# A causal attention stage whose head loads and head store move from SyncE's queue to GpSimd's, with prefetch hints on three loops' back branches

## The chip, the cores and the metric

The kernel runs on one core of a Trainium2 chip. The metric is the device time of one execution in microseconds (us). The engines are TensorE (PE; its weight loads are PEld), VectorE (DVE), ScalarE (ACT), GpSimd (POOL) and SyncE (SP). Each has an instruction stream of its own, and they meet only through semaphores. DMAs are issued by one of these streams and carried out by 16 DMA engines.

## The reference, cut to what matters

One hybrid layer: windowed attention, a feed-forward part, causal attention with relative positions, and the feed-forward part again. The change lies in the causal attention, on B = 2 sequences of 2048 tokens with 16 heads of 16 features:

```python
Q, K, V = (proj(Wq), proj(Wk), proj(Wv))
scores = jnp.einsum('bhqd,bhkd->bhqk', Q, K) / SCALE
rel_k = pek[idx]
scores = scores + jnp.einsum('bhqd,qkd->bhqk', Q, rel_k) / SCALE
scores = jnp.where(causal[None, None], scores, -jnp.inf)
attn = jax.nn.softmax(scores, axis=-1)
out = jnp.einsum('bhqk,bhkd->bhqd', attn, V)
out = out + jnp.einsum('bhqk,qkd->bhqd', attn, rel_v)
```

## The kernel before, in words

The kernel is a row of stages: `project_stage`, `window_stage`, `ffn_stage`, `project_stage` again, `causal_stage` and `ffn_stage`. Each ends with a barrier of all engines.

`causal_stage` has 32 heads (two sequences of 16). A turn `t` works on two heads (`HEADS = 2`), so there are 16 turns. A head has 16 units (`UNITS_HEAD`), a unit being the 128 query rows that one pass takes. Every engine walks the same steps `n`, 32 a turn. What belongs to unit `m` is done at step `m + LAGS[...]`, so work of neighbouring units and heads overlaps as in a pipeline: relative scores 6 steps ahead, the exchange through DRAM of the skewed bias and probability rows around it, the far blocks 3 to 6 steps behind, the weighing with V up to 9 behind, and the combined output 12 behind.

Turn 0 and turn 15 are written out. Turns 1 to 14 are one loop, which each engine has for itself: for PE, DVE and ACT it stands in `emit` (L1267, its branch is counted to L1273), for SP at the end of its block (its branch is counted to L1555). The loop is entered without a jump over code and left by falling through, so its closing branch runs 14 times and is taken 13 times.

A head's inputs stand in two buffers each, `qs`, `ks` and `vh`, indexed by the head's place in the turn. `load_rows` fills `qs` by its parts 0 to 2 and `ks` by parts 3 to 5, and `load_v` fills `vh`. The results of a head stand in `oh` and are stored to `att` by `head_over`. SP issues all of them, and besides them, for every pair of units, the four DMAs `store_r`, `load_bias`, `store_p` and `load_w` (80 DMAs a turn in all). SP's order is that of its steps: the next head's `qs` loads come at the step after the last far blocks of the head before, behind a wait for the two PSUM banks in which those stand, then one `ks` load at each of the next three steps; `load_v` waits for the last weighing (`pv_done`), `head_over` for the combined output (`o_done`). PE's first use of new `qs` is the relative-score product (L1755), four steps after the first loads' place. `L1610` is a memset that DVE does only in a head's first two units, 128x256 in the first.

In the causal stage GpSimd makes an identity and two edge tiles at the start and has nothing else to do.

Of the kernel before, what the change touches and what calls it, by code (L numbers as in the profile page):

```python
# [13 lines left out]
B, L, D = 2, 2048, 256  # L14
NTOK = B * L
CK = D // P
H = 16
DH = D // H
# [7 lines left out]
MASKED = -1e30  # L26
# [1166 lines left out]
def causal_stage(nc, name, att, qk, v, pek, pev, bias_rows, prob_rows):  # L1193
# [17 lines left out]
    HEADS = 2  # L1211
    UNITS = HEADS * UNITS_HEAD
    turns = B * H // HEADS
# [52 lines left out]
    def emit(engine, steps):  # L1266


        def turn(t, first, last):
            for n in range(-LEAD if first else 0, UNITS + (TAIL if last else 0)):  # L1270
                steps(t, n, lambda m: (m >= 0 or not first) and (m < UNITS or not last))
        turn(0, True, False)
        with engine.Fori(1, turns - 1) as t:  # L1273
            turn(t, False, False)
        turn(turns - 1, False, True)
# [59 lines left out]
    with Stage(nc, name) as s:  # L1335
# [82 lines left out]
        def _(sp):  # L1418
# [4 lines left out]

            def load_v(k, batch, h):
                sp.dma_start(vh[:, k, :, :], v[batch, h, :, :, :]).then_inc(v_loaded[k], 16)

            def load_rows(part, k, batch, h):

                a, (n, copies, left, right) = part // 3, STACK_RUNS[part % 3]
                sp.dma_start((qs, ks)[a][n * DH:(n + copies) * DH, k, :],  # L1430
                             stack_rows(qk, a, (left, right)[a], copies, h, 1, batch, 0, L)[:, 0, :])\
                    .then_inc((q_loaded, k_loaded)[a][k], 16)

            for part in range(6):
                load_rows(part, 0, 0, 0)
            sp.wait_ge(setup, 5)
# [4 lines left out]
            for edge, at in ((edge0, 0), (edge1, NEAR)):  # L1441
                for u in range(2):
                    sp.dma_start(bias_rows[:, :, u, at:at + P].rearrange("s p c -> p s c"),
                                 edge[:, None, :].to_broadcast([P, PAIR_SLOTS, P])).then_inc(edges_stored, 16)
            load_v(0, 0, 0)
            for part in range(6):
                load_rows(part, 1, 0, 1)
            load_v(1, 0, 1)
            sp.wait_ge(edges_stored, 16 * 4)

            def turn(t, first, last):
# [10 lines left out]
                nxt = None if last else sp.snap(t + 1)  # L1462
                if not last:
                    batch_n, head_n = sp.snap(nxt // (H // HEADS)), sp.snap((nxt % (H // HEADS)) * HEADS)
                batch, head = sp.snap(t // (H // HEADS)), sp.snap((t % (H // HEADS)) * HEADS)

# [39 lines left out]
                todo = {"store_r": store_r, "load_bias": load_bias, "store_p": store_p, "load_w": load_w}  # L1506

                def head_over(m):

                    k = (m // UNITS_HEAD) % HEADS  # L1510
                    prev = m < 0
                    wait_both((o_done[k], head_groups[0 if prev else 1]))
                    sp.sem_inc(passed, 1)
                    bb, hh = (batch_p, head_p) if prev else (batch, head)
                    sp.dma_start(att_v[bb, :, :, hh + k, :], oh[:, k, :, :]).then_inc(head_stored[k], 16)

                head_groups = {0: sp.snap(t * GPH), 1: sp.snap(t * GPH + GPH)}
                if not first:
                    batch_p = sp.snap((t - 1) // (H // HEADS))
                    head_p = sp.snap(((t - 1) % (H // HEADS)) * HEADS)  # L1520
                for n in range(-LEAD if first else 0, UNITS + (TAIL + 3 if last else 0)):
                    for what, step in (("load_bias", "shift"), ("store_r", "relate"), ("load_w", "load"), ("store_p", "store")):
                        j = pair_at(n, step, lambda m: (m >= 0 or not first) and (m < UNITS or not last))
                        if j is not None:
                            todo[what](j)
                    m = n - LAGS["combine"] - 2
# [4 lines left out]
                    for part in range(4):  # L1531
                        m = n - LAGS["far"] - 4 - part
                        if m % UNITS_HEAD == UNITS_HEAD - 1 and ((0 <= m < UNITS and not last) or (m < 0 and not first)):
                            prev = m < 0
                            k = HEADS - 1 if prev else m // UNITS_HEAD
                            if part == 0:
# [4 lines left out]
                                wait_both(*over)  # L1541
                                sp.sem_inc(passed, 1)
                            for x in ((0, 1, 2), (3,), (4,), (5,))[part]:
# [3 lines left out]
                    if m % UNITS_HEAD == UNITS_HEAD - 1 and ((0 <= m < UNITS and not last) or (m < 0 and not first)):  # L1547
                        prev = m < 0
                        k = HEADS - 1 if prev else m // UNITS_HEAD
                        wait_both((pv_done[k], head_groups[0 if prev else 1]))  # L1550
                        sp.sem_inc(passed, 1)
# [9 lines left out]
        @block.gpsimd  # L1561
        def _(pool):
            make_identity(nc, pool, ident, zeroed, ident_ready)
            nc.gpsimd.memset(edge0[:, :], 0.0).then_inc(edges_set, 1)
            nc.gpsimd.memset(edge1[:, :], MASKED).then_inc(edges_set, 1)

# [375 lines left out]
```

## Time and profile before

| | |
|---|---|
| median of 3 runs | 2805.5 us (2804.93 to 2810.59) |
| the profiled execution | 2819.41 us, of which the span from first to last instruction is 2817.6 us |
| mean granted TensorE clock | 0.946 of full speed |
| causal stage | about 926 to 2456 us of the span |
| PE, DVE, ACT, POOL busy | 89%, 62%, 56%, 4% of the span |

The profiled execution is 13.9 us over the median of the plain runs. Times in rows are from the start of its span. "SPq" and "POOLq" are the sequencers that wait, branch and issue DMAs, and they are not counted as busy.

### The profile page before, as it was taken

What the parts mean: (1) busy time and instruction counts of PE and PEld (TensorE: products, weight loads), DVE (VectorE), ACT (ScalarE), POOL (GpSimd) and SP (SyncE); (2) the same over time, 40 slices, a digit from 0 to 9 for tenths busy, and PEclk for the clock granted to TensorE, in tenths of its full rate; (3) what the DMA queues carried; (4) which work ended last, traced back from release to release, by engine and by line L of the source; (5) the groups of instructions that cost most, each with busy time, mean ns of one, the idle gap of its engine ahead of it and who ended that gap; (6) DMA issues with size and microseconds to landing.
All of it is one profiled execution on the core that took longest, in us unless ns stands there. A gap on an engine that the chain in (4) does not pass through costs nothing. (4 is left out here: it accounts for less than half of the span.)

```text
span 2817.6 us, 55887 instructions
## 1 busy us (share of the span) xinstructions
PE 2505.6 (89%) x17253; PEld 1414.1 (50%) x17316; DVE 1756.6 (62%) x5647; ACT 1569.3 (56%) x3230; POOL 105.8 (4%) x110
## 2 busy tenths in 40 slices
PE   7578787999969499999998999999999999789998
PEld 4355454666645244444444444444444444357766
DVE  6476676222237488877887788778777888522221
ACT  3355454333324377777776776777677777523322
POOL 2300000000013000000000000000000000000000
PEclk9888888999989699999999999999999999989999
DMA  6676764411037698888978897878887989541100
GB/s 184 184 137 132 129 123 84 131 46 45 23 98 199 193 273 263 247 240 238 270 234 241 236 267 235 247 232 267 232 247 239 268 238 268 150 122 46 44 17 15
DMA packets 472955, 498.84 MB, mean 177 GB/s; under 512 B 115972, under 2 KB 432824, under 8 KB 472760
## 3 DMA queue, kind: packets, MB, share of 16 engines
q1 hardware_dynamic: 472760, 496.64, 64.0%
q8 instruction: 74, 1.21, 0.2%
q14 instruction: 121, 0.99, 0.1%
HBM read 276.27 MB, written 220.21 MB: 176 GB/s over the span
## 5 line engine op out<-in xcount | busy, mean ns | idle before, releaser
L1598 DVE TENSOR_REDUCE ca_top<-ca_ps 128x1 f32<-128x512 f32 (+3 forms) x896 | 501.3, 583 | 79.4 <-PE ca_ps L1779 76.7
L1714 ACT ACTIVATE ca_pt<-ca_ps 128x512 f32<-128x512 f32 (+3 forms) x896 | 432.4, 522 | 109.3 <-PE ca_ps L1810 100.4
L1779 PE MATMUL ca_ps<-ca_ks,ca_qs 96*128 96x512 bf16 (+3 forms) x1408 | 413.2, 337 | 25.4 <-DVE ca_top L1598 13.6
L1850 PE MATMUL ca_ps_o<-ca_pt,ca_vh 128*17 128x512 f32 (+3 forms) x2560 | 371.0, 554 | 3.4
L1725 ACT ACTIVATE ca_p<-ca_p,ca_negtop 128x384 f32<-128x384 f32 (+2 forms) x512 | 306.8, 599 | 31.1 <-DVE ca_negtop L1619 30.3
L1810 PE MATMUL ca_ps<-ca_qs,ca_ks 99*128 99x512 bf16 (+3 forms) x896 | 269.7, 349 | 38.1 <-DVE ca_pt L1392 37.6
L1614 DVE CUSTOM_DVE_ANT_0 ca_p<-ca_ps,ca_bias 128x384 f32<-128x384 f32 (+2 forms) x512 | 270.3, 528 | 22.5 <-issue 22.1
L1788 PE MATMUL ca_ps<-ca_ident,ca_p 128*128 128x128 f32 x1440 | 250.1, 280 | 19.9 <-ACT ca_p L1725 11.3
L1686 ACT ACTIVATE ca_r_sb<-ca_ps 128x512 f32<-128x512 f32 x256 | 152.9, 599 | 122.2 <-PE ca_ps L1755 120.3
L1686 ACT ACTIVATE ca_wt<-ca_ps 128x512 f32<-128x512 f32 x192 | 114.7, 597 | 186.2 <-PE ca_ps L1766 181.9
L1766 PEld LDWEIGHTS ca_ps<-ca_ident,ca_w 128*128 128x128 f32 x1024 | 110.0, 141 | 188.0 <-issue 183.6
L1779 PEld LDWEIGHTS ca_ps<-ca_ks,ca_qs 96*128 96x128 bf16 x1408 | 135.5, 98 | 131.9 <-DVE ca_top L1598 27.8
L1392 DVE COPY ca_pt<-ca_ps 128x384 f32<-128x384 f32 (+2 forms) x256 | 129.2, 505 | 113.7 <-issue 55.9
L1788 PEld LDWEIGHTS ca_ps<-ca_ident,ca_p 128*128 128x128 f32 x1440 | 172.9, 144 | 45.8 <-issue 24.6
L1766 PE MATMUL ca_ps<-ca_ident,ca_w 128*128 128x128 f32 x1024 | 166.5, 285 | 2.8 <-DMA ca_w<-prob_rows 2.7
L1850 PE MATMUL ca_ps_o<-ca_wt,ca_pev_d 128*17 128x512 f32 x512 | 142.6, 595 | 0.0
L1076 ACT ACTIVATE wa_pt<-wa_ps_p 128x512 f32<-128x512 f32 x128 | 76.4, 597 | 111.6 <-PE wa_ps_p L1128 111.6
L1027 DVE TENSOR_REDUCE wa_top<-wa_ps_s 128x4 f32<-128x512 f32 x128 | 88.5, 691 | 66.8 <-PE wa_ps_s L1117 63.3
L1810 PEld LDWEIGHTS ca_ps<-ca_qs,ca_ks 99*128 99x128 bf16 x896 | 84.2, 100 | 90.0 <-DVE ca_pt L1392 41.2
L1686 ACT ACTIVATE ca_pt<-ca_ps 128x384 f32<-128x384 f32 x256 | 126.9, 496 | 0.2
L1755 PEld LDWEIGHTS ca_ps<-ca_pek_s,ca_qs 96*128 96x128 bf16 x512 | 38.1, 99 | 157.5 <-issue 142.2
L770 PE MATMUL fb_ps_h<-fb_xt,fb_sw 128*128 128x512 f32 x256 | 116.0, 603 | 0.9 <-DVE fb_xt L605 0.9
(212 smaller groups left out, 3818.8 us busy)
## 6 DMA issues: line engine op xcount, KB each, us to landing
ca_bias<-bias_rows SPq DMA_DIRECT2D x256, 384.0 KB, 4.3
prob_rows<-ca_p SPq DMA_DIRECT2D x256, 384.0 KB, 4.3
bias_rows<-ca_r_sb SPq DMA_DIRECT2D x256, 256.0 KB, 3.6
ca_w<-prob_rows SPq DMA_DIRECT2D x256, 256.0 KB, 3.9
qk_a<-pa_parts SPq DMA_DIRECT2D x32, 384.0 KB, 2.6
qk_b<-pb_parts SPq DMA_DIRECT2D x32, 384.0 KB, 2.7
wa_vh<-v_a SPq DMA_DIRECT2D x16, 544.0 KB, 16.0
wa_ks<-qk_a SPq DMA_DIRECT2D x8, 864.0 KB, 14.6
```

The source lines that it names most:

```text
L770: last = nc.tensor.matmul(ps_h[:, 2 * (c % 2) + n, :], w[:, ck, c * P:(c + 1) * P], xt[:, k, ck, :], start=ck == 0, stop=ck == CK - 1)
L1392: copy(pt[:, b0:b0 + blocks, (i % 4) * P:(i % 4 + 1) * P], ps[:, bank, 0:blocks * P].rearrange("p (b q) -> p b q", q=P))\
L1598: nc.vector.tensor_reduce(top[:, m % 2, c:c + 1], ps[:, bank, 0:far[c][1]], AX.X, ALU.max)\
L1614: nc.vector.tensor_tensor_reduce(out=p[:, sl, NEAR - keys:NEAR], in0=ps[:, bank, 0:keys], in1=bias[:, sl, NEAR - keys:NEAR], scale=1.0, sc ...
L1686: return nc.scalar.activation(out, in_, ACT.Copy)
L1714: nc.scalar.activation(pt[:, PT_AT[g % GPH] + b, q0:GROUP], ps[:, bank, q0:GROUP], ACT.Exp)\
L1725: nc.scalar.activation(row, row, ACT.Exp, bias=negtop[:, sl:sl + 1]).then_inc(expd[sl], 1)
L1766: last = nc.tensor.transpose(ps[:, bank, u * MAX_REL + c * P:u * MAX_REL + (c + 1) * P], w[:, j % PAIR_SLOTS, u, c * P:(c + 1) * P], ident ...
L1779: nc.tensor.matmul(ps[:, bank, 0:keys], qs[0:STACK, k, i * P:(i + 1) * P], ks[0:STACK, k, k0:k0 + keys], start=True, stop=True).then_inc(b ...
L1788: last = nc.tensor.transpose(ps[:, bank, b * P:(b + 1) * P], p[:, m % SLOTS, (3 - blocks + b) * P:(4 - blocks + b) * P], ident[:, :])
L1810: nc.tensor.matmul(ps[:, bank, q0:GROUP], ks[:, k, b * P:(b + 1) * P], qs[:, k, gi * GROUP + q0:(gi + 1) * GROUP], start=True, stop=True). ...
L1850: done = nc.tensor.matmul(ps_o[ct * CT:ct * CT + DV, q0:GROUP], left, right[:, q0:GROUP], start=n < tiles, stop=n >= len(parts) - tiles, s ...
```

## The change

The two kinds of edit are independent. First, `load_rows`, `load_v` and `head_over`, with their waits, leave SP's stream and stand in GpSimd's, which gets a turn loop of its own. GpSimd's stream holds nothing else in this stage, so the steps between these DMAs no longer pace them. The waits ahead of them are the same. The last wait of the stage for `head_stored` goes with them. At the start all 14 loads for the first two heads stand together behind GpSimd's memsets, where SP had put 7 of them behind the setup DMAs. Second, the turn loops of PE, DVE, ACT and GpSimd carry a hint: one more instruction at the head of the body that names the loop's closing branch and its target. SP's loop has none.

```diff
@@ emit
-        with engine.Fori(1, turns - 1) as t:
+        with nc.Fori(1, turns - 1, engines=[engine.engine], hint_back_edge=True) as t:
             turn(t, False, False)
@@ block.sync
-            def load_v(k, batch, h):
-                sp.dma_start(vh[:, k, :, :], v[batch, h, :, :, :]).then_inc(v_loaded[k], 16)
-            def load_rows(part, k, batch, h):
...
-            for part in range(6):
-                load_rows(part, 0, 0, 0)
             sp.wait_ge(setup, 5)
...
-            load_v(0, 0, 0)
-            for part in range(6):
-                load_rows(part, 1, 0, 1)
-            load_v(1, 0, 1)
             sp.wait_ge(edges_stored, 16 * 4)
...
-                def head_over(m):
...
-                    sp.dma_start(att_v[bb, :, :, hh + k, :], oh[:, k, :, :]).then_inc(head_stored[k], 16)
+            with sp.Fori(1, turns - 1) as t:
+                turn(t, False, False)
@@ block.gpsimd
+            def load_v(k, batch, h):
+                pool.dma_start(vh[:, k, :, :], v[batch, h, :, :, :]).then_inc(v_loaded[k], 16)
+            def load_rows(part, k, batch, h):
...
+                pool.dma_start((qs, ks)[a][n * DH:(n + copies) * DH, k, :],
+                             stack_rows(qk, a, (left, right)[a], copies, h, 1, batch, 0, L)[:, 0, :])\
+                    .then_inc((q_loaded, k_loaded)[a][k], 16)
+            for k in range(HEADS):
+                for part in range(6):
+                    load_rows(part, k, 0, k)
+                load_v(k, 0, k)
...
+                    pool.dma_start(att_v[bb, :, :, hh + k, :], oh[:, k, :, :]).then_inc(head_stored[k], 16)
...
                             for x in ((0, 1, 2), (3,), (4,), (5,))[part]:
                                 load_rows(x, k, *((batch, head + k) if prev else (batch_n, head_n + k)))
...
             turn(0, True, False)
-            with sp.Fori(1, turns - 1) as t:
+            with nc.Fori(1, turns - 1, engines=[pool.engine], hint_back_edge=True) as t:
                 turn(t, False, False)
             turn(turns - 1, False, True)
             for k in range(HEADS):
-                sp.wait_ge(head_stored[k], 16 * turns)
+                pool.wait_ge(head_stored[k], 16 * turns)
```

VectorE at the head of its turn loop, before (L1273 is the loop's, "ISA" at L1273 the counter's register work, L1392 a copy out of PSUM into `pt`):

```order
L1273 UNCONDITIONAL_BRANCH
L1273 ISA
L1390 ISA
L1392 COPY ca_pt<-ca_ps 128x3x128
L1606 REGISTER_ALU
```

And VectorE at the same place in the changed kernel:

```order
L1273 UNCONDITIONAL_BRANCH
L1273 BRANCH_PREFETCH_HINT
L1273 ISA
L1390 ISA
L1392 COPY ca_pt<-ca_ps 128x3x128
```

One instruction came in ahead of the body; what follows is the same, and PE's and ACT's loops begin alike.

SyncE in its turn loop before, where the first of the turn's two head loads stands (L1503, L1493, L1483 and L1473 are the exchange DMAs, L1430 `load_rows`):

```order
L1473 DMA bias_rows<-ca_r_sb 256x1x256
L1430 ISA x2
L1430 DMA ca_qs<-qk_b 48x2048
L1430 DMA ca_qs<-qk_b 32x2048
L1430 DMA ca_qs<-qk_b 16x2048
L1503 DMA ca_w<-prob_rows 128x2x256
L1493 DMA prob_rows<-ca_p 128x768
L1430 ISA
L1430 DMA ca_ks<-qk_b 48x2048
L1483 DMA ca_bias<-bias_rows 128x2x384
```

GpSimd in its turn loop in the changed kernel, for the same head (L1510 is `load_rows`, L1505 `load_v`, L1538 the store in `head_over`):

```order
L1510 ISA x2
L1510 DMA ca_qs<-qk_b 48x2048
L1510 DMA ca_qs<-qk_b 32x2048
L1510 DMA ca_qs<-qk_b 16x2048
L1510 ISA
L1510 DMA ca_ks<-qk_b 48x2048
L1510 ISA
L1510 DMA ca_ks<-qk_b 32x2048
L1510 ISA
L1510 DMA ca_ks<-qk_b 16x2048
```

The three `qs` loads and the three `ks` loads of a head now stand one behind another, with no exchange DMA between them and no wait after the first.

## Rows read from the trace of the kernel before

**Rows 1.** The page: the span.

```profile
span 2817.6 us, 55887 instructions
```

**Rows 2.** Windows: stretch, its us, busy us by engine (instructions), clock, DMA share, GB/s.

```profile
926.00:2456.00 1530.00, 1404.95 (x9378) 681.14 (x9378) 1211.91 (x4362) 1080.81 (x2241) 0.58 (x3) 0.96 0.83 243
```

**Rows 3.** Waits of PE and DVE, 1035 to 2345 us: total us, times, longest.

```profile
PE ca_ps L1810 <- DVE ca_pt L1392: 37.6, 13, 4.4
...
DVE ca_pt L1392 <- issue: 55.9, 13, 5.8
```

**Rows 4.** DVE's and ACT's loop instructions: ns min/median/max, first and last start.

```profile
L1273 DVEq COMPARE_BRANCH  x14: 55/63/68, 1122.8 to 2346.3; - x14
L1273 DVEq FUSED_REGOPS  x13: 74/74/80, 1126.8 to 2256.8; - x13
...
L1273 ACTq COMPARE_BRANCH  x14: 40/45/45, 1120.6 to 2344.1; - x14
L1273 ACTq FUSED_REGOPS  x13: 50/50/56, 1120.8 to 2251.4; - x13
```

**Rows 5.** DMA queues that load code, 1215 to 1225.5 us: packets, MB, share.

```profile
q14 instruction: 4, 0.03, 1.6%
```

**Rows 6.** Timeline, DVE, first unit of a head: start us, us, instruction.

```profile
1035.57 0.27 DVE L1610 MEMSET ca_p<- 128x256 f32 x1
...
1079.61 0.27 DVE L1610 MEMSET ca_p<- 128x256 f32 x1
...
1127.57 0.27 DVE L1610 MEMSET ca_p<- 128x256 f32 x1
...
2303.11 0.27 DVE L1610 MEMSET ca_p<- 128x256 f32 x1
...
2347.06 0.27 DVE L1610 MEMSET ca_p<- 128x256 f32 x1
```

**Rows 7.** Timeline, DVE and PE, behind a back branch, then at a head without one.

```profile
1220.96 0.56 DVE L1392 COPY ca_pt<-ca_ps 128x384 f32<-128x384 f32 x1 [4.31 <-issue]
...
1221.58 0.34 PE L1810 MATMUL ca_ps<-ca_qs,ca_ks 99*128 99x384 bf16 x1 [2.91 <-DVE ca_pt L1392]
...
1224.03 1.91 PE L1850 MATMUL ca_ps_o<-ca_pt,ca_vh 128*17 128x512 f32 x8
...
1270.24 1.05 PE L1850 MATMUL ca_ps_o<-ca_pt,ca_vh 128*17 128x512 f32 x8
```

**Rows 8.** Windows, behind a back branch and at the same steps without one.

```profile
1222.30:1229.20 6.90, 6.13 (x27) 2.11 (x31) 4.26 (x17) 2.82 (x8) 0.00 (x0) 0.51 0.27 89
1268.00:1274.90 6.90, 6.90 (x53) 3.21 (x50) 5.32 (x24) 5.41 (x12) 0.00 (x0) 1.00 0.90 273
```

**Rows 9.** Timeline: last far blocks, `qs` loads, their landing, their first use.

```profile
1237.07 0.49 PE L1810 MATMUL ca_ps<-ca_qs,ca_ks 99*128 99x384 bf16 x3
...
1240.54 1.29 SPq L1430 DMA_DIRECT2D ca_qs<-qk_b  x3
...
1248.08 0.38 PE L1755 MATMUL ca_ps<-ca_pek_s,ca_qs 96*128 96x256 bf16 x2
...
DMA to landing us min/median/max: 3.0/3.1/3.3
```

**Rows 10.** The stage's start: SP's timeline, and the edge DMAs' us to landing.

```profile
937.53 2.51 SPq L1443 DMA_DIRECT2D bias_rows<-ca_edge  x4
...
944.65 0.61 SPq L1473 DMA_DIRECT2D bias_rows<-ca_r_sb  x1
...
bias_rows<-ca_edge SPq DMA_DIRECT2D x4, 256.0 KB, 3.0
```

**Rows 11.** The head stores of SP: issue ns, landing us, and the last wait.

```profile
L1515 SPq DMA_DIRECT2D att<-ca_oh x32: 378/389/2618, 1027.7 to 2452.2; - x32
...
DMA to landing us min/median/max: 3.0/5.1/6.3
...
SPq L1559 <- DMA att<-ca_oh: 2.6, 1, 2.6
```

More of the change, by code:

```diff
@@ L1422, in _ @@
             sp.dma_start(pev0[:, :], bass.AP(pev.tensor, pev.offset, [[0, P], [1, DH]])).then_inc(c_loaded, 16)
-            def load_v(k, batch, h):
-                sp.dma_start(vh[:, k, :, :], v[batch, h, :, :, :]).then_inc(v_loaded[k], 16)
-            def load_rows(part, k, batch, h):
[L1429 to L1432, printed above, removed]
-            for part in range(6):
-                load_rows(part, 0, 0, 0)
             sp.wait_ge(setup, 5)
@@ L1460, in wait_both @@
                         sp.wait_ge(what, value)
[L1462 to L1465, printed above, removed]
                 def store_r(j):
@@ L1506, in turn @@
                 todo = {"store_r": store_r, "load_bias": load_bias, "store_p": store_p, "load_w": load_w}
-                def head_over(m):
[L1510 to L1514, printed above, removed]
-                    sp.dma_start(att_v[bb, :, :, hh + k, :], oh[:, k, :, :]).then_inc(head_stored[k], 16)
[L1517 to L1520, printed above, removed]
                 for n in range(-LEAD if first else 0, UNITS + (TAIL + 3 if last else 0)):
@@ L1525, in turn, with _, wait_both, head_over @@
                             todo[what](j)
+            turn(0, True, False)
+            with sp.Fori(1, turns - 1) as t:
+                turn(t, False, False)
+            turn(turns - 1, False, True)
+        @block.gpsimd
+        def _(pool):
+            make_identity(nc, pool, ident, zeroed, ident_ready)
+            nc.gpsimd.memset(edge0[:, :], 0.0).then_inc(edges_set, 1)
+            nc.gpsimd.memset(edge1[:, :], MASKED).then_inc(edges_set, 1)
+            def load_v(k, batch, h):
+                pool.dma_start(vh[:, k, :, :], v[batch, h, :, :, :]).then_inc(v_loaded[k], 16)
+            def load_rows(part, k, batch, h):
+                a, (n, copies, left, right) = part // 3, STACK_RUNS[part % 3]
+                pool.dma_start((qs, ks)[a][n * DH:(n + copies) * DH, k, :],
[5 more added lines that the diff above has]
+                load_v(k, 0, k)
+            def turn(t, first, last):
+                nxt = None if last else pool.snap(t + 1)
+                if not last:
+                    batch_n, head_n = pool.snap(nxt // (H // HEADS)), pool.snap((nxt % (H // HEADS)) * HEADS)
+                batch, head = pool.snap(t // (H // HEADS)), pool.snap((t % (H // HEADS)) * HEADS)
+                def wait_both(*pairs):
+                    values = [v if isinstance(v, int) else pool.to_reg(v) for _, v in pairs]
+                    for (what, _), value in zip(pairs, values):
+                        pool.wait_ge(what, value)
+                def head_over(m):
+                    k = (m // UNITS_HEAD) % HEADS
+                    prev = m < 0
+                    wait_both((o_done[k], head_groups[0 if prev else 1]))
+                    pool.sem_inc(passed, 1)
+                    bb, hh = (batch_p, head_p) if prev else (batch, head)
+                    pool.dma_start(att_v[bb, :, :, hh + k, :], oh[:, k, :, :]).then_inc(head_stored[k], 16)
+                head_groups = {0: pool.snap(t * GPH), 1: pool.snap(t * GPH + GPH)}
+                if not first:
+                    batch_p = pool.snap((t - 1) // (H // HEADS))
+                    head_p = pool.snap(((t - 1) % (H // HEADS)) * HEADS)
+                for n in range(0, UNITS + (TAIL + 3 if last else 0)):
@@ L1541, in turn @@
                                 wait_both(*over)
-                                sp.sem_inc(passed, 1)
+                                pool.sem_inc(passed, 1)
                             for x in ((0, 1, 2), (3,), (4,), (5,))[part]:
@@ L1550, in turn @@
                         wait_both((pv_done[k], head_groups[0 if prev else 1]))
-                        sp.sem_inc(passed, 1)
+                        pool.sem_inc(passed, 1)
                         load_v(k, *((batch, head + k) if prev else (batch_n, head_n + k)))
             turn(0, True, False)
-            with sp.Fori(1, turns - 1) as t:
+            with nc.Fori(1, turns - 1, engines=[pool.engine], hint_back_edge=True) as t:
                 turn(t, False, False)
@@ L1558, in _ @@
             for k in range(HEADS):
-                sp.wait_ge(head_stored[k], 16 * turns)
[L1561 to L1565, printed above, removed]
+                pool.wait_ge(head_stored[k], 16 * turns)
         @block.vector
```

## The prediction

> **What bounds the kernel now.** I read the span [rows 1], then the windows by stage, then the waits of each engine inside the causal stage, and last the timeline around what those waits pointed to. The causal stage is 1530 of the 2817.6 us, and in it PE is busy for 1404.95 us, 92%, against 1211.91 of DVE and 1080.81 of ACT [rows 2]. PE sets the pace, so a microsecond counts where PE stands still or runs slowly. The change can touch nothing outside this stage.
>
> In the loop, the waits view gives PE one large wait: 13 times, 37.6 us in all, before L1810, for a copy by DVE. DVE's own row in the same view says that this copy (L1392) came late for no reason but "issue", also 13 times, 55.9 us in all, 4.3 us each [rows 3]. Thirteen is the number of taken back branches. DVE's loop instructions confirm the place: its branch stands at 1122.8 and the next instruction, the loop counter's, at 1126.8. ACT makes the same jump from 1120.6 to 1120.8 [rows 4]. So DVE's code, and not ACT's, is missing after the jump, and the queue that loads code shows 4 packets in the ten microseconds around the branch [rows 5].
>
> What one such stall costs can be read without a model, because a turn has two heads with the same work and only one of them begins behind the branch. DVE's memset L1610 marks the first unit of each. From the first head of turn 1 to its second, 1035.57 to 1079.61, are 44.04 us, and from the second head of turn 14 to the first of turn 15, where the branch falls through, 2303.11 to 2347.06, are 43.95 us [rows 6]. Neither holds a stall, so an undisturbed turn is 88.0 us. The 14 turns of the loop, 1035.57 to 2347.06, took 1311.5 us [rows 6] where 14 x 88.0 is 1231.9. The 13 taken branches cost **79.6 us, 6.1 each**.
>
> Of the 6.1, PE's wait is 37.6 / 13 = 2.9. PE covers the other 1.4 us of DVE's 4.3 from what stands ready. The rest comes behind the wait: the same eight matmuls L1850 take 1.91 us there and 1.05 us at the next head, which no branch precedes [rows 7]. The granted clock in the 6.9 us from 1222.3 is 0.51 of full speed, the lower of the two levels (1.2 GHz, not 2.4), and PE starts 27 matmuls; at the same steps of the other head it is 1.00 and 53 [rows 8]. Half of 6.9 is 3.4, and 2.9 + 3.4 is about the 6.1 found. Before the clock fell, PE had stood for 2.9 us. So most of the price is a clock that falls behind the gap, and it goes if the gap goes.
>
> **The change part by part.**
>
> *The hint on DVE's loop.* It adds one sequencer instruction per turn, of the size of the loop's others (55 to 80 ns [rows 4]), under DVE's idle time (20% of the stage by [rows 2]). Its effect is in no row of before. Bounds: nothing, if the code is fetched no sooner, and 79.6 us, if it is there at the jump as ACT's is. The hint stands at the head of the body, a whole turn (88 us) before its branch, while DVE's silence, the load included, is 4.3 us, so I take the upper end, less an allowance of 0.5 us per branch (6.5 us) for the code behind the first piece, which must still follow: -79.6 + 6.5 = **-73.1**. What is late next once the stall is gone is nothing new: the undisturbed heads show PE at 6.90 of 6.90 us with the DMA engines at 0.90 [rows 8], and that pace is already the 88.0.
>
> The Trainium skill, "Runtime: NRT & Kernel Launch", section "Instruction fetch mechanics", says that an engine other than PE holds 512 instructions in two blocks, PE 2048, and that a taken branch out of that window waits for a fetch. By that rule DVE stalls and the three others need no hint; the trace agrees for DVE (4.3 us) and ACT (0.2 us from branch to next instruction).
>
> *The hints on PE, ACT and GpSimd.* ACT jumps in 0.2 us already [rows 4], and PE has no wait of its own at the branch [rows 3]. Nothing to gain, one small instruction per turn each: 13 x 0.06 = 0.8 us if none of it were hidden. I take 0.
>
> *SP's relief in the loop.* SP loses 16 DMAs a turn of 80. Neither PE nor DVE shows a wait for the exchange DMAs in [rows 3], so a sooner exchange gives nothing: 0. If it had cover that I do not see, the bound is again the 88.0 us turn, which it reached with SP's load in place.
>
> *GpSimd's `qs` loads.* These are what PE meets first. For the head in [rows 9], PE starts the last three far blocks at 1237.07 and they end at 1237.56. SP issues three loads from 1240.54, 0.43 us each; the last starts at about 1241.4 and lands 3.1 us later, at 1244.5. PE uses it at 1248.08. So SP leaves 3.6 us of slack. GpSimd has nothing ahead of its wait and can start at 1237.6, 10.5 us before the use. What a load costs on GpSimd no row shows. From below it is SP's 0.43 us, from above the longest issue of a head store, 2.6 us [rows 11]. Even at 2.6 the last of three lands at 1237.6 + 7.8 + 3.1 = 1248.5, 0.4 us late. At 1 to 1.5 us, nearer to the ordinary issue, it is hidden by 3 us or more. I take 0, with the bound 30 heads x 0.4 = 12 us. The `ks` and `vh` loads are used later still, and the head store has a whole turn until `oh` is written again.
>
> *Start of the stage.* SP no longer issues eight loads between its edge DMAs, which end at 937.53 + 2.51 = 940.04, and its first exchange store at 944.65. That store still has to wait for the edges to land, 3.0 us after the last issue, so for 943.0 [rows 10]. Gain up to 1.6 us; I take **-1.5**. GpSimd's own start is early enough, since PE cannot begin before the setup chain of SP.
>
> *End of the stage.* The barrier waits for the last head store, 2.6 us on SP's queue [rows 11]. That store lands in 3.0 us alone and 5.1 in the median of the loop, up to 6.3 [rows 11]. From GpSimd I take the longest, 3 us more: **+3**, between 0 and 10.
>
> **The sum.** -73.1 - 1.5 + 3 = -71.6. Against the profiled execution's own time, 2819.4 us, that is 2747.8; it stands 13.9 us above the median of the plain runs, and so the prediction is 2805.5 - 71.6 = **2734 us**.
>
> **The rivals.**
>
> *The hint shortens the stall only.* It may act only when the last piece of the body is reached, a moment before the branch. Then perhaps half of the 4.3 us stays, 2.1; PE covers 1.4 of it and waits for 0.7. The clock may or may not fall: 0.7 to 0.7 + 3.2 = 3.9 us per branch, so 13 x 2.2 to 5.4 saved, 28 to 70 us, times of 2737 to 2779, middle 2758. For it speaks that DVE's buffer must already drop code to hold the body; against it, that the hint stands where it does.
>
> *The hint does nothing.* Then only the start and end change: 2805.5 - 1.5 + 3 = 2807 us. It would show as 13 waits of 4.3 us again.
>
> *The hints hurt where no code is missing.* If a hint makes PE or ACT load again what they hold, each microsecond per turn on PE costs 13 us; at 2 us, 2734 + 26 = 2760. The rows of before cannot exclude it.
>
> *GpSimd issues too slowly, and the kernel ends slower.* With p us per load the last `qs` row lands 3p + 3.1 after the gate, and lateness is 3p + 3.1 - 10.5, 30 times. It eats the whole gain of 71.6 when lateness is 2.4 us, p = 3.3; at p = 4 the time is 2734 + 30 x 4.6 = 2872 us. Against it: 3.3 us is above the longest issue in [rows 11], the head store's. For it: GpSimd has issued no DMA in this kernel, and DVE is 79% busy beside it.
>
> The Trainium skill, "SBUF — State Buffer", in its box on VectorE blocking DMAs, speaks for this rival: a DMA from GpSimd's queue is prepared by GpSimd's own cores, and one of 620 ns took 3100 ns beside a VectorE copy that held the port they share. By its 3.1 us the last load would land 1.9 us late and the time, as an estimate from that page, would be 2734 + 57 = 2791 us. No run of before shows a DMA from this queue.
>
> *The transfers gang up.* Six loads of a head now leave together and could delay the exchange. The 88.0 us turn already holds a DMA share of 0.90 [rows 8], so there is little room, but the exchange runs steps ahead of its use; I count this in the forecast's own range.
>
> **How the numbers follow.** The forecast (stall gone) has 0.50, its own range 2719 to 2748: allowance 0 to 1.5 us per branch, start and end by their bounds. The shortened stall has 0.20, no effect 0.14, GpSimd too slow 0.10 (half of that still faster than before), harm by the other hints 0.06 (half of it still faster). Faster by over 0.2% (5.6 us, about what a measurement of this kernel can tell from no change): 0.50 + 0.20 + 0.05 + 0.03 = 0.78. Within 0.2%, 2799.9 to 2811.1: most of "no effect", 0.10. Slower: 0.04 + 0.05 + 0.03 = 0.12. The range reaches from 2718 through the shortened stall and the milder forms of the two harmful cases up to 2804, where part of "no effect" lies inside.
>
> **What the profile after would show.** If right: no wait of DVE for "issue" before L1392's copy, 44 us from L1610 to L1610 in both heads of every turn, a granted clock of 1.00 through the loop, and a loop some 73 us shorter. If the stall is only shortened: 13 such waits of about 2 us. If GpSimd is late: PE waits before L1755 for `ca_qs`, 30 times. The forecast would be wrong above all if a back branch without its code costs the same with the hint, or if PE's or ACT's jump grows.

## The result, and the profile after

The changed kernel takes 2776.5 us, median of 4 runs (2770.7 to 2779.4), where the kernel before takes 2805.2 (2804.9 to 2810.6): a ratio of 0.9891, 95% interval 0.987 to 0.9911. That is 28.8 us less. I had forecast 71.6 less, 2734 us. The profiled execution took 2777.4 us, within a microsecond of its median.

The page, and the waits from 1033 to 2298 us (engine, tile and line, then what was waited for; total us, times, longest). Lines 1273 to 1427 of the file stand where they did; L1810 of before is L1823 here, L1610 is L1623, L1850 is L1863, L1779 is L1792 and L1766 is L1779.

```profile
span 2775.8 us, 56032 instructions
```

```profile
DVE ca_pt L1392 <- issue: 27.0, 14, 2.9
...
PE ca_ps L1823 <- DVE ca_pt L1392: 8.3, 10, 1.5
```

These answer to [rows 3]. DVE's silence behind the branch is still there, but 1.9 us each and not 4.3, and PE's wait for it fell from 37.6 to 8.3 us.

DVE's loop instructions (ns, first and last start): the hint is what the diff says, and it stands first in the body, a whole turn before the branch it speaks of.

```profile
L1273 DVEq BRANCH_PREFETCH_HINT  x14: 39/39/56, 1032.7 to 2209.9; - x14
...
L1273 DVEq COMPARE_BRANCH  x14: 61/68/80, 1120.8 to 2298.0; - x14
```

The first unit of turn 1, of turn 15 and of turn 15's second head (start us, us):

```profile
1033.60 0.27 DVE L1623 MEMSET ca_p<- 128x256 f32 x1
...
2298.76 0.27 DVE L1623 MEMSET ca_p<- 128x256 f32 x1
...
2347.08 0.27 DVE L1623 MEMSET ca_p<- 128x256 f32 x1
```

The loop takes 2298.8 - 1033.6 = 1265.2 us, and was 1311.5 by [rows 6]. But the head behind it takes 2347.1 - 2298.8 = 48.3 us, where [rows 6] has 44 for each head without a stall.

Two of the 13 branches, DVE and PE, from the timeline. First the one at 1120.8 us, then the one at 1304.2:

```profile
1123.82 0.56 DVE L1392 COPY ca_pt<-ca_ps 128x384 f32<-128x384 f32 x1 [2.95 <-issue]
...
1124.43 0.34 PE L1823 MATMUL ca_ps<-ca_qs,ca_ks 99*128 99x384 bf16 x1 [1.54 <-DVE ca_pt L1392]
...
1126.89 1.91 PE L1863 MATMUL ca_ps_o<-ca_pt,ca_vh 128*17 128x512 f32 x8
```

```profile
1305.82 0.56 DVE L1392 COPY ca_pt<-ca_ps 128x384 f32<-128x384 f32 x1 [1.52 <-issue]
1306.43 0.34 PE L1823 MATMUL ca_ps<-ca_qs,ca_ks 99*128 99x384 bf16 x1
...
1308.55 1.05 PE L1863 MATMUL ca_ps_o<-ca_pt,ca_vh 128*17 128x512 f32 x8
```

At the first, PE waits 1.54 us and its clock falls (eight matmuls in 1.91 us). At the second DVE is silent for 1.52 us, PE has work that covers it, and the clock stays (1.05 us). In the trace's clock record the clock fell behind all 13 branches before, for 71.7 us in all, and behind 5 after, for 20.5 us.

The head behind the loop, from the timeline, ACT, PE and DVE. Two engines are silent that were not silent there before:

```profile
2325.59 0.28 ACT L1727 ACTIVATE ca_pt<-ca_ps 128x128 f32<-128x128 f32 x1 [1.68 <-issue]
...
2326.53 0.39 PE L1823 MATMUL ca_ps<-ca_qs,ca_ks 99*128 99x512 bf16 x1 [1.75 <-ACT ca_qs L1699]
...
2330.53 0.69 DVE L1401 COPY ca_wt<-ca_ps 128x512 f32<-128x512 f32 x1 [1.97 <-issue]
```

GpSimd's DMAs (ns min/median/max of one, first and last start):

```profile
L1510 POOL DMA_DIRECT2D ca_qs<-qk_b x96: 488/507/730, 927.3 to 2314.7; - x96
...
DMA to landing us min/median/max: 2.8/3.2/7.2
```

```profile
L1538 POOL DMA_DIRECT2D att<-ca_oh x32: 1152/1197/1207, 1019.5 to 2409.5; - x32
```

A `qs` load costs GpSimd half a microsecond (SP's took 0.37 in the median, 0.43 in the three of [rows 9]), and no wait of PE for `ca_qs` loads appears. The end, GpSimd's last store and the next stage's first instruction:

```profile
2409.51 1.15 POOL L1538 DMA_DIRECT2D att<-ca_oh  x1 [31.50 <-issue]
2416.01 0.20 POOL L99 MEMSET fb_ident<- 128x128 f32 x1 [5.35 <-POOLq L63]
```

That is 6.5 us. SP's last store at 2452.2 [rows 11] was followed by the next stage 4.3 us later, at 2456.5.

### The profile page after: what moved, and what is told of

It is laid out like the page before. It is cut to its first block and busy times, and to the rows that moved or that the text cites. A ratio compares the mean times of both kernels' runs of the same rounds, so it can differ in the third digit from the quotient of the medians.

```text
span 2775.8 us, 56032 instructions
## 1 busy us (share of the span) xinstructions
PE 2483.8 (89%) x17253; PEld 1406.6 (51%) x17316; DVE 1756.3 (63%) x5647; ACT 1571.6 (57%) x3230; POOL 259.5 (9%) x366
## 5 line engine op out<-in xcount | busy, mean ns | idle before, releaser
L1792 PE MATMUL ca_ps<-ca_ks,ca_qs 96*128 96x512 bf16 (+3 forms) x1408 | 412.5, 336 | 26.0 <-DVE ca_top L1611 13.9
L1863 PE MATMUL ca_ps_o<-ca_pt,ca_vh 128*17 128x512 f32 (+3 forms) x2560 | 362.8, 540 | 3.1
L1823 PE MATMUL ca_ps<-ca_qs,ca_ks 99*128 99x512 bf16 (+3 forms) x896 | 265.4, 343 | 11.6 <-DVE ca_pt L1392 8.3
L1779 PEld LDWEIGHTS ca_ps<-ca_ident,ca_w 128*128 128x128 f32 x1024 | 110.3, 141 | 187.9 <-issue 183.3
L1792 PEld LDWEIGHTS ca_ps<-ca_ks,ca_qs 96*128 96x128 bf16 x1408 | 135.2, 98 | 133.0 <-DVE ca_top L1611 28.3
L1392 DVE COPY ca_pt<-ca_ps 128x384 f32<-128x384 f32 (+2 forms) x256 | 129.3, 505 | 71.4 <-PE ca_ps L1801 42.1
L1779 PE MATMUL ca_ps<-ca_ident,ca_w 128*128 128x128 f32 x1024 | 167.1, 286 | 3.6 <-DMA ca_w<-prob_rows 3.6
L1863 PE MATMUL ca_ps_o<-ca_wt,ca_pev_d 128*17 128x512 f32 x512 | 142.4, 594 | 0.0
L1510 POOL DMA_DIRECT2D ca_qs<-qk_b x96 | 48.7, 512 | 878.1 <-PE ca_ps L1823 878.1
L1117 PE MATMUL wa_ps_s<-wa_ks,wa_qs 96*64 96x128 bf16 x1024 | 57.0, 237 | 75.1 <-DMA wa_ks<-qk_a 53.8
```

Of the source, the lines that this page charges most:

```text
L1392: copy(pt[:, b0:b0 + blocks, (i % 4) * P:(i % 4 + 1) * P], ps[:, bank, 0:blocks * P].rearrange("p (b q) -> p b q", q=P))\
L1779: last = nc.tensor.transpose(ps[:, bank, u * MAX_REL + c * P:u * MAX_REL + (c + 1) * P], w[:, j % PAIR_SLOTS, u, c * P:(c + 1) * P], ident ...
L1792: nc.tensor.matmul(ps[:, bank, 0:keys], qs[0:STACK, k, i * P:(i + 1) * P], ks[0:STACK, k, k0:k0 + keys], start=True, stop=True).then_inc(b ...
L1823: nc.tensor.matmul(ps[:, bank, q0:GROUP], ks[:, k, b * P:(b + 1) * P], qs[:, k, gi * GROUP + q0:(gi + 1) * GROUP], start=True, stop=True). ...
L1863: done = nc.tensor.matmul(ps_o[ct * CT:ct * CT + DV, q0:GROUP], left, right[:, q0:GROUP], start=n < tiles, stop=n >= len(parts) - tiles, s ...
```

## The experiments

Two quantities are compared below. **The gap** is the time from the end of DVE's taken branch to the start of its next instruction that is no sequencer's, mean of the 13. **The loop** is the time from turn 1's first memset to turn 15's, undisturbed 14 x 88.0 = 1232 us. Both come from one profile of each kernel, and two profiles of the kernel before differ by 10 us in the loop (1311.5 and 1301.1) and by 0.6 us in the gap (4.31 and 3.74). A **piece** is a stretch of 128 instructions of DVE's code, which is fetched as one packet of 8192 bytes. The medians of before in the three comparisons were 2811.8, 2806.2 and 2809.7 us, so kernels are compared by their ratios to it.

**The hints alone.** The kernel before with the hint on PE, DVE and ACT; SP keeps all DMAs.

```
-        with engine.Fori(1, turns - 1) as t:
+        with nc.Fori(1, turns - 1, engines=[engine.engine], hint_back_edge=True) as t:
```

> The kernel before with the hints on the loops of PE, DVE and ACT alone; SP keeps the head loads and the store. Late-hint theory: the gain comes from the hint alone, DVE's silence at the back branch falls from 4.3 to about 2 us as in the changed kernel (27.0 us in 14 waits), and the time is 2770 to 2785 us. Rival, the gain comes from SP's relief: the waits stay at 4.3 us and the time is within 0.3% of the kernel before. Rival, GpSimd's DMAs are what keeps the stall at 2 us: it falls under 1 us here and the time is 2735 to 2750 us.

Measured: 2789.6 us, ratio 0.992 (0.99 to 0.9939). That is 4.6 us above the expected range, with a median of before 6.6 us above that of the result. Gap 2.28 us, loop 1274.0, 10 falls of the clock. Its waits, 1033 to 2290 us:

```profile
DVE ca_pt L1392 <- issue: 29.9, 14, 3.1
...
PE ca_ps L1810 <- DVE ca_pt L1392: 11.5, 12, 1.6
```

So the hint by itself leaves 2.3 us of the gap: the shortfall is here and not in GpSimd's part.

**The move alone.** The changed kernel with plain loops: `nc.Fori(..., hint_back_edge=True)` is `engine.Fori(1, turns - 1)` and `pool.Fori(1, turns - 1)` again.

> The changed kernel without any hint: loads and store from GpSimd, plain loops. Late-hint theory: 13 waits of 4.3 us as before, start 1 to 3 us earlier, end 2 to 3 us later, time 2800 to 2810 us. Rival, SP's relief matters: 2780 us or less.

Measured: 2802.5 us, ratio 0.996 (0.9945 to 0.9976). Gap 3.35 us, loop 1294.5.

```profile
DVE ca_pt L1392 <- issue: 43.4, 13, 6.0
...
PE ca_ps L1823 <- DVE ca_pt L1392: 25.1, 13, 4.6
```

The time is in the expected range, but not by the expected way: the move, which I had priced at nothing in the loop, shortens the gap too. The two ratios multiply to 0.988, which is the whole change (0.9891).

**The move and the hint on DVE alone.**

```
+        with nc.Fori(1, turns - 1, engines=[engine.engine],
+                     hint_back_edge=engine.engine == mybir.EngineType.DVE) as t:
...
+            with pool.Fori(1, turns - 1) as t:
```

> The changed kernel with the hint on DVE's loop alone, none on PE, ACT and GpSimd. If the hints of PE and ACT do nothing in the loop and leave the code behind the loop unfetched at its end, the 13 waits of about 2 us stay, ACT's wait for issue of 1.7 us in turn 15 is gone, turn 15's first head takes 44 us instead of 48.3, and the time is 3 to 5 us under the changed kernel: about 2772. Rival, ACT's or PE's hint carries part of the gain: the time is longer than the changed kernel's.

Measured: 2783.0 us, ratio 0.9897 (0.9875 to 0.9919), the same as the whole change: the hints on PE, ACT and GpSimd are worth nothing. Gap 2.13 us, loop 1268.0, 7 falls of the clock. The expectation missed behind the loop, where the head took 47.7 us and not 44, and so the kernel is not 3 to 5 us faster. Its waits from 2299 to 2350 us:

```profile
DVE ca_wt L1401 <- issue: 2.9, 1, 2.9
PE ca_ps L1792 <- DVE ca_wt L1401: 2.6, 1, 2.6
```

ACT has no such wait now. So DVE and ACT each stall once behind the loop when they are hinted, and not when they aren't (DVE's wait there is 0.3 us in the second profile of before). PE's wait for "issue" there is 0.7 us at most, and GpSimd shows none.

**All hints, and DVE's body placed at the start of a piece of code.** The rest is the changed kernel. `head_slot` fills up with no-ops until the body's first instruction has this place in its piece of 128.

```
+        with nc.Fori(1, turns - 1, engines=[engine.engine], hint_back_edge=True,
+                     head_slot={engine.engine: 0} if engine.engine == mybir.EngineType.DVE else None) as t:
```

> The changed kernel with DVE's loop head placed on the first instruction of a code block, everything else as it was. The body then covers four pieces of 128 instructions instead of five, and its branch stands some 37 instructions behind the start of the last piece instead of fewer than 8. Late-hint theory: the load of the target starts some 8 us before the branch, DVE's silence falls under 0.5 us, the clock stays up, and the loop's turns take 88 us: 2735 to 2748 us. Rival, a hinted jump out of the buffer has a fixed price of 2 us wherever it stands: 2770 to 2780 us, as the changed kernel.

Measured: 2750.9 us, ratio 0.9775 (0.9757 to 0.9793). Gap 0.49 us, loop 1236.6, no fall of the clock in it, and no packet of the code queue from 1130 to 2250 us. DVE's body of 421 instructions now lies in four pieces, not five. Behind the loop the price is the highest of all, a head of 51.2 us (waits, 2271 to 2330 us):

```profile
DVE ca_p L1628 <- issue: 5.0, 1, 5.0
...
ACT ca_pt L1728 <- issue: 2.1, 1, 2.1
```

**The placement without hints, and without the move.** The kernel before with `head_slot` 0 on DVE and no hint.

> The kernel before, with one thing changed: DVE's loop body is placed so that it begins at the start of a piece of code (128 instructions); nothing is moved to GpSimd and there is no hint. The body of some 420 instructions then lies in four pieces instead of five. Theory A (the gap at the branch is nothing but the load of the piece that holds the loop's first instruction, and four pieces are held at once): no packet of the instruction queue in the loop, DVE's gap from branch to next instruction falls from 4.3 to under 0.5 us, no fall of the clock, and the loop takes about 1237 us as it did with this placement and the hint, not 1311; with no hint the first head behind the loop takes 44 to 46 us, not 51. Median about 2805 - 75 = 2730 to 2745 us. Rival B (the hint was needed too, the placement alone leaves the load): loop above 1270 us and a median above 2765. Rival C (the cost behind the loop is the placement's and not the hint's): the loop as in A, but the first head behind it still takes 49 us or more.

Measured: 2801.1 us, ratio 0.9983 (0.9971 to 0.9995). My theory fell: gap 3.50 us, loop 1295.4, and 13 falls of the clock. Its waits, and its code packets from 1130 to 2250 us (packets, MB, share):

```profile
DVE ca_pt L1392 <- issue: 46.2, 14, 4.5
...
PE ca_ps L1810 <- DVE ca_pt L1392: 27.1, 13, 3.1
```

```profile
q14 instruction: 60, 0.49, 0.1%
```

Five packets a turn for a body of four pieces. Relative to a branch they start at about +1.3, +5.0, +30, +58 and, before the next branch, -7.5 us. At the last three starts DVE is 0 to 11 instructions past place 128, 256 or 384 of its body: on entering a piece it fetches the next. The last is the one to see. DVE enters its fourth piece, the body's last 36 instructions, 9.4 us before the branch, and the packet that follows can only be the piece behind the loop, a fifth. It takes the place of the first, for a packet has to come again after the branch. With the hint there is no packet at all, so four pieces stay. Placement and hint give their gain only together.

**The same with the move.** The kernel of the move alone, with `head_slot` 0 on DVE and no hint.

> The kernel after without any hint, with DVE's loop body placed at the start of a piece. Theory A: the same loop as in the placement with hints (about 1237 us, no packet of the instruction queue), and a first head behind the loop of 44 to 46 us where the hints gave 51: median about 5 us under the 2751 measured with hints, 2741 to 2748 us. Against the placement without the move it tells what the move is worth when no code load stands at the branch: by the theory that the move helped only by letting the code load through sooner, nothing in the loop, and about +1 us (start -1.5, end +2.2): equal within 0.2%. Rival: the move has a worth of its own in the loop (the 8 to 9 us by which the move alone was faster): then this kernel is 0.3% faster than the placement alone.

Measured: 2794.8 us, ratio 0.997 (0.9958 to 0.9982), gap 3.11 us, loop 1288.1. Theory A fell here for the same reason. Beside the kernel before it, the move again shortens the gap, from 3.50 us.

```profile
DVE ca_pt L1393 <- issue: 40.3, 13, 3.5
```

**The head store alone on GpSimd.** No hint, no placement; SP keeps the loads.

```
...
+                    pool.dma_start(att_v[bb, :, :, hh + k, :], oh[:, k, :, :]).then_inc(head_stored[k], 16)
...
```

> The kernel before with only the head store issued from GpSimd; the loads stay with SP, no hint. Near the branch the head store and the qs loads both stand on SP's queue ahead of the bias load. Theory A (what shortened the gap from 4.3 to 3.35 us in the kernel that only moves work is that the 2048-packet store and the loads no longer push the transfers onto the code load; the head store is the larger of the two): gap 3.4 to 3.8 us, loop 1295 to 1303 us, median about 2797 to 2801 us. Rival B (the moved loads do it): gap 4.1 us or more, loop within 3 us of 1311, median 2805 to 2808, as only the end of the stage changes, by +2.2.

Measured: 2800.3 us, ratio 0.9985 (0.9973 to 0.9997). Gap 3.21 us and loop 1290.7, more than was expected of it:

```profile
DVE ca_pt L1392 <- issue: 41.6, 13, 4.0
...
PE ca_ps L1833 <- DVE ca_pt L1392: 23.3, 13, 2.6
```

**The loads alone on GpSimd.** The counterpart: `load_rows` and `load_v` move, the head store stays with SP. No hint.

```
...
+                pool.dma_start((qs, ks)[a][n * DH:(n + copies) * DH, k, :],
...
```

> The kernel before with only the loads of qs, ks and v issued from GpSimd; the head store stays with SP, no hint, no placement. Moving the store alone gave a gap of 3.2 us and a loop of 1290.7 us, as much as moving both (3.35 and 1294.5). Theory A (the head store's 2048 packets beside the code load are what the move takes away): gap at the branch 3.8 to 4.4 us and a loop as long as before's ordinary one, 1296 to 1303 us or more; the first turn 99 to 100 us instead of 102; median 2802 to 2806 us. Rival B (any relief of SP that lets the bias load leave early does it, and the two parts do not add): gap 3.1 to 3.4, loop 1290 to 1295, median 2793 to 2799 us.

Measured: 2806.0 us, ratio 0.999 (0.9976 to 1.0004). Gap 3.73 us, loop 1302.1:

```profile
DVE ca_pt L1392 <- issue: 48.3, 13, 4.7
...
PE ca_ps L1823 <- DVE ca_pt L1392: 30.0, 13, 3.3
```

By these profiles the 14 loads a turn that leave SP do nothing in the loop, and the 2 head stores do all of it. The plain runs do not tell the two kernels apart (0.9985 and 0.999, with overlapping intervals). But the gap is 3.50 us or more in all four unhinted profiles with the store on SP (4.31, 3.73, 3.50, and 3.74 in the profile that follows) and 3.35 or less in all three with it on GpSimd (3.35, 3.21, 3.11). The first turn is shorter with the loads moved, 99.2 us against 102.4.

**The kernel before once more.**

> The kernel before, unchanged, profiled a second time. The first profile's own time, 2819.4 us, lies above each of the 25 plain runs of before in the last comparison (2798.7 to 2813.7), while the profiles of the other kernels lie within 8 us of their medians. Theory A (part of the 79.6 us that I read as the price of 13 branches belonged to that one execution, whose clock fell for 71.4 us in the loop): this profile has a span near 2803, a loop of 1296 to 1303 us and falls of the clock of 47 to 60 us, so that a branch costs 4.9 to 5.5 us and not 6.1. Rival B (the price was read rightly, and profile and plain runs differ elsewhere): loop within 3 us of 1311.5 again.

Measured: 2807.5 us, one run, a span of 2805.8, gap 3.74 us. Its waits, and its memsets at the loop's two ends:

```profile
DVE ca_pt L1392 <- issue: 48.5, 13, 5.4
...
PE ca_ps L1810 <- DVE ca_pt L1392: 30.2, 13, 4.0
```

```profile
1036.48 0.27 DVE L1610 MEMSET ca_p<- 128x256 f32 x1
...
2337.55 0.27 DVE L1610 MEMSET ca_p<- 128x256 f32 x1
```

The loop is 1301.1 us, the clock is low in it for 61.4, and 13 branches cost 1301.1 - 1231.9 = 69.2 us, 5.3 each. The execution that I priced from, with 79.6, was 10 us dearer in the same loop.

**The branch farther behind a piece boundary.** The move, the hint on DVE alone, and `head_slot` 111: five pieces again, but the last begins 19 instructions before the branch.

> The kernel after with the hint on DVE's loop alone, and DVE's body placed to begin at instruction 111 of a piece: still five pieces, but the branch now lies some 19 instructions (about 4 us of DVE's time) behind the last piece boundary instead of 0 to 8. Theory A (a hint asks for the target when the last piece of the body is begun, so that it is late only by the time it has had): the target is asked for 4 us ahead of the branch and DVE's gap is under 1 us there; since the body's head now ends 17 instructions into the loop, a second stall of 0 to 2 us may come where the next piece is needed, as nothing asks for it sooner. Loop 1240 to 1262 us, median 2748 to 2770. Rival B (a hinted branch costs about 2 us wherever it lies, or the target is asked for only by the branch): gap 2 us or more, loop 1265 us or more, median 2775 us or more.

Measured: 2761.4 us, ratio 0.9853 (0.9837 to 0.987). Gap 0.76 us, the same at all branches, loop 1253.5, one fall of the clock. Code packets from 1294 to 1295 us, 4 us before the branch at 1298.3, and then DVE behind it:

```profile
q14 instruction: 1, 0.01, 1.9%
```

```profile
1299.14 0.56 DVE L1393 COPY ca_pt<-ca_ps 128x384 f32<-128x384 f32 x1 [0.75 <-issue]
...
1301.46 0.16 DVE L1650 TENSOR_TENSOR ca_neg_rest<-ca_negtop,ca_neg_parts 128x4 f32<-128x4 f32 x1 [0.87 <-DVE ca_neg_parts L1646]
```

The target's packet starts 3.9 us before the branch, 0.6 us after DVE enters the last piece at 4.6, and most of the gap is gone. The loss has moved: 17 instructions into the body (128 - 111), which is L1650, the next piece is missing, DVE stands for 0.87 us, and PE waits for it (1033 to 2270 us):

```profile
PE ca_ps L1812 <- DVE ca_neg_parts L1654: 18.2, 13, 1.7
```

The same wait is 6.0 us, 14 times, in the kernel with four pieces and all hints; the difference of 12 us is most of the 17 by which this loop is longer. The profile puts DVE's own wait down to DVE's L1646; that the same instruction comes 0.03 us behind its predecessor's end in the four-piece kernel speaks for the code.

**Placement and hint on DVE alone, without and with the move.**

```
+        with nc.Fori(1, turns - 1, engines=[engine.engine], hint_back_edge=engine.engine == mybir.EngineType.DVE,
+                     head_slot={engine.engine: 0} if engine.engine == mybir.EngineType.DVE else None) as t:
```

> The kernel before with two things changed on DVE's loop alone: its body begins at the start of a piece of code, and its back branch is hinted. Nothing is moved to GpSimd, the other engines have no hint. Theory A (four pieces are held; without the hint the piece behind the branch is loaded too and drives out the body's first piece, and with it nothing is loaded): no packet of the instruction queue in the loop, loop about 1237 us, as in the kernel with all hints and the move. The first head behind the loop costs 49 us instead of 51, since ACT, not hinted, has its code. Median: 2806 - 63 = 2743, less 2 for ACT, plus 2 for the start (the first turn is some 2.5 us shorter where the loads are moved), less 2 for the end: 2739 to 2746 us. Rival B (a hint on SP's or another engine, or the move, is needed for the result): loop above 1245 us, median above 2752.

> The same two changes on DVE's loop, with the loads and the head store moved to GpSimd and no other hint. Theory A (the move helps the loop only through the code load at the branch, and there is none here): loop equal to that of the version without the move within 2 us, the first turn about 2.5 us shorter, the end about 2.2 us longer: medians equal within 0.15%, both 2738 to 2746 us. Rival B (the move has a worth of its own, the 4 to 11 us seen without this placement): 0.15 to 0.4% faster than the version without it, 2730 to 2737 us.

Measured: 2749.2 us, ratio 0.9792 (0.9772 to 0.9811), without the move, and 2748.2 us, 0.9783 (0.9764 to 0.9803), with it. Gap 0.49 and loop 1236 us in both, no code packet from 1130 to 2250 us. Of the first:

```profile
DVE ca_pt L1393 <- issue: 7.1, 14, 0.8
```

```profile
1035.78 0.27 DVE L1611 MEMSET ca_p<- 128x256 f32 x1
...
2271.84 0.27 DVE L1611 MEMSET ca_p<- 128x256 f32 x1
```

With no code load at the branch the move is worth nothing in the loop (1236.1 us without it, 1236.0 with it), as the theory of the move says; a worth of 0.15% elsewhere is within the noise of the ratios. Both medians lie 2 to 3 us above what I had written, in a comparison whose median of before was 3.5 us higher too; the head behind the loop takes 47.7 and 49.0 us. These two, and the kernel with all hints (0.9775), are the fastest and not told apart by their intervals; the two-line change on the kernel before gets all of it.

## Why the prediction was wrong

The span fell by 2805.8 - 2775.8 = 30.0 us against the second profile of before, and its parts can be read from the memsets. All terms are single profiles, and the two profiles of before differ by 10 us in the loop, so that only the hints' term stands well clear of that spread. The move's is borne out by its ratio in plain runs (0.996, interval 0.9945 to 0.9976).

| | forecast | from the profiles |
|---|---|---|
| loop, the hints | -73.1 | -27.1 (1301.1 to 1274.0, hints alone) |
| loop, the move | 0 | -8.8 (1274.0 to 1265.2) |
| first turn and start | -1.5 | -2.9 (first turn 102.4 to 99.3, its start +0.3) |
| head behind the loop | none | +4.4 (43.95 to 48.32) |
| the rest, to the end | +3 | +4.5 (424.2 to 428.7) |
| sum | -71.6 | -29.9 |

**What bounds the kernel.** Right: PE in the causal stage, and the code missing at DVE's taken branch. With the code there and nothing else changed the loop falls from 1301.1 to 1236.1 us.

**The price of a branch.** Mis-sized by 10 us. 79.6 came from one execution, and that one was 13.9 above its median; I took the difference into account only as an offset of the whole and not as a sign that the stall itself was long in it. The 54 plain runs of before reached 2817.4 us at most, and the profile had shown 2819.4. The clock's part I had also read from one fall of 6.8 us, where the 13 falls of that profile last 5.5 us in the mean (71.7 / 13) and those of the second 4.7 (61.4 / 13).

**The hint on DVE's loop: the failed step.** I took the upper end, -73.1, because the hint stands a turn ahead of its branch; the hints alone gave -27.1. Standing a turn ahead did not bring the code a turn ahead. The runs showed in its place: the target's code comes when the last piece of the body is entered. In the changed kernel that is at most some 8 instructions before the branch (an estimate, from where its other packets start), and the packet starts from 0.6 us before the branch to 0.9 behind it; unhinted it never starts sooner than 1.0 behind. At 112 of the 130 branches of the ten kernels with a packet at the branch, hinted and not, DVE resumes 1.9 to 2.2 us behind the packet's start. So the hint takes about 1.4 us off the gap (3.35 to 2.06 with the move, 3.74 to 2.28 without) and leaves 2.1. With the packet 3.9 us ahead, 0.76 is left at the branch. This is my rival of the shortened stall, which had a chance of 0.20, 2.1 us left by its estimate and a range of 2737 to 2779 us: it came to 2776.5, near its upper end, as some clock falls stay. The mechanism was the right one; the half that it took for the size was a guess, and that it came so close is luck.

The Trainium skill, "Runtime: NRT & Kernel Launch", section "Instruction fetch mechanics", gives these engines a buffer of 512 instructions that is filled in sequence. The trace agrees on the amount: with the hint 421 instructions in four pieces of 128 cause no load in the loop, and in five pieces five loads a turn, where the second profile of before has six. It agrees on the sequence as well, since without a hint the piece behind the loop is fetched and costs the first one its place. It does not agree on the two blocks that the prediction took over: DVE's packets are of 8192 bytes, four of 128 instructions and not two of 256. I had used the rule to say which engine stalls, though DVE's body of 420 instructions is shorter than 512; it stalls because the body touches five pieces. ACT's body has 233. Code packets from 1130 to 2250 us, of the second profile of before and of the changed kernel:

```profile
q14 instruction: 73, 0.60, 0.2%
...
q14 instruction: 61, 0.50, 0.1%
```

**The other hints.** The forecast of 0 holds for the loop (0.9897 with DVE's alone, 0.9891 with all). Behind the loop it does not.

**What I did not foresee at all: the exit.** With the hint DVE loads one packet a turn less, that of the piece behind the loop, and DVE and ACT each stand once behind the loop, I take it for want of that code: 2.0 us for DVE and 1.7 for ACT after the change, 2.9 for DVE with the hint on it alone, 5.0 with DVE's body in four pieces. Without a hint the head behind the loop takes 43.6 to 44.1 us in every profile, with one 47.7 to 51.2, but for the placement at 111, where it was 44.9; what sets its size was not tried. It is paid once, not 13 times; in a loop of few turns it would count for more.

**SP's relief in the loop.** Also wrong, for a reason outside the waits view that I argued from. It isn't PE that gains from it but the code load. The head store was issued close to the branch, and I take the packet of code to be held up by data on the same engines. For it speaks the share of time that the 16 DMA engines are busy in the first microsecond behind the branch: 0.76 in the second profile of before, 0.65 with the loads moved, but 0.25 with the store moved and 0.19 with both; the gaps are 3.74, 3.73, 3.21 and 3.35 us. With the store gone from SP's queue the bias load starts 2.2 to 3.4 us before the branch and not 1.5 to 2.3, the first branch left out. With no code load at the branch the move gives nothing. Whether the store's own data holds the code packet up or the later bias load does was not separated.

**GpSimd's loads.** Right: 0.51 us each where I bounded 0.43 to 2.6, and PE never waits for them. The Trainium skill, "SBUF — State Buffer", in its box on VectorE blocking DMAs, would have a DMA from this queue held up beside a VectorE copy that holds the port they share (620 ns to 3100). Here the 96 `qs` loads took 488 to 730 ns to issue with DVE 81% busy (1212.63 us of 926 to 2416) and landed in 3.2 us in the median, so the trace does not show that case.

**Start and end.** Right in sign and about in size: -2.9 for -1.5, +4.5 for +3. Eight loads, not the seven named ahead of the prediction, leave SP's queue behind the setup DMAs. The moved store's end is 6.5 us from the next stage where it was 4.3, which is 2.2 of the 4.5; the rest is not explained.

**The forecast's own range.** 2719 to 2748 does not follow from its stated terms. An allowance of 0 to 1.5 us per branch, the start's 0 to 1.6 and the end's 0 to 10 give 2724 to 2756. Nothing above hangs on it.

## What to carry to other kernels

A loop whose body comes near what the engine holds pays at each back branch by where its code lies. Count the pieces that it touches and place it so that they are one fewer, together with a hint. Placement alone gave 0.2% here, the hints alone 0.8%, both on VectorE's loop 2.1%. A hint for the back branch acts at the last piece boundary before it and saves what that leaves. It has a price once behind the loop, so it belongs only on the engine that stalls. And price a stall from an execution that lies at the median: the profile that lay above all plain runs had a stall 10 us too dear in it.

## What the runs showed of the hardware

- DVE's code comes in packets of 8192 bytes, 128 instructions (the second stall, 17 instructions behind a place of 111, shows the boundary). With the body placed and unhinted, a packet starts when DVE is 0 to 11 instructions into the piece before it. DVE mostly resumes 1.9 to 2.2 us behind the start of the packet it wants. Unhinted, that packet starts 1.0 us behind the branch at the earliest.
- PE's granted clock against DVE's gap, over 156 branches of twelve profiles (the last two experiments, with gaps of 0.49 us and no fall, left out): with gaps under 1.8 us it fell once in 36, from 1.8 to 2.1 twice in 7, from 2.1 to 3.5 us 75 times in 78, mostly for 3.4 us, and above 3.5 us at all 35, of which 23 for 6.8 us. PE itself waits less than the gap, 1.54 us where it is 2.95. So half a microsecond less of a gap can be worth 1.7 us more (half of 3.4), or nothing beside it.
- GpSimd issues a `qs` load of 64 KB to 192 KB in 0.5 us and the head store in 1.2 us (medians), against SP's 0.37 and 0.39.
